# Identity products on TensorE in the opening steps of a fused transformer block

## The diff under test

A helper transposes the identity matrix (128x128, f32) n times into the first 128 columns of the bank that later collects the projection; nothing reads these results, and the projection's first matmul overwrites them. 110 of them are put in seven places: 20 as soon as the constants are ready, 26 after the first turned context, 10 ahead of the first K and V, 8 ahead of the turned V, 12 ahead of the first queries, then 4 and 20 ahead of the first two steps' scores, and 10 ahead of the first turned probabilities. They wait for nothing but the constants and their place in TensorE's order.

```diff
+                def keep_clock(n):
+                    for _ in range(n):
+                        pe.transpose(wo_bank[:, 0:P], ident[:, :], ident[:, :])
+
                 def step(b0, r):
                     nb, npar, ok = ahead(b0, r, 1)
+                    if at(b0, r, -1):
+                        keep_clock(4)
+                    if at(b0, r, 0):
+                        keep_clock(20)
                     if there(b0, r + 1):
                         scores(b0, r + 1)
...
+                    if at(b0, r, 0):
+                        keep_clock(10)
                     if there(b0, r):
                         pT(b0, r, 0)
...
                 pe.wait_ge(const_done, CONSTS)
+                keep_clock(20)
                 cT(0, 0)
+                keep_clock(26)
                 xT(0)
                 pe.wait_ge(w_low, WKV + 1)
+                keep_clock(10)
                 kv(0)
+                keep_clock(8)
                 v(0)
+                keep_clock(12)
                 pe.wait_ge(w_low, WQ + 1)
                 loop(pe, step)
```

## What the kernel has to compute

```python
# x, ctx: 16 batches x 256 tokens x 256 features, f32; 16 heads of 64, one shared K and V head
x = x + tanh(g_xattn[0]) * multi_query_attention(layernorm(x), ctx, Wq, Wk, Wv, Wo)   # causal
x = x + tanh(g_ffn[0])   * (gelu((layernorm(x) @ U1) @ V1 + b1) @ U2 @ V2 + b2)
x = x + tanh(g_xattn[1]) * single_head_attention(layernorm(x), ctx, Wq1, Wk1, Wv1)
x = x + tanh(g_ffn[1])   * ternary_swiglu(layernorm(x), w_gate, w_up, w_down)
```

## The kernel as it stood

| what | value |
|---|---|
| time, median of three runs | 895.77 us |
| profiled execution: its own time, its span | 893.78 us, 892.0 us |
| TensorE busy in the span | 842.3 us, 94% |
| TensorE busy from 50 to 400 us | 100% in every stretch read |
| TensorE busy by stretch: 0 to 10, 10 to 15, 15 to 20, 20 to 25 us | 1.08, 2.73, 3.58, 4.46 us |
| the next: 25 to 30, 30 to 35, 35 to 40, 40 to 45 us | 3.06, 4.21, 5.00, 5.00 us |
| granted clock 25 to 30 and 30 to 35 us; other stretches of the first 100 us | 0.82 and 0.84; 1.00 |
| VectorE's low part of the query weights (WqL) | starts 13.86, takes 2.29 us |

### Its profile

The page is one execution under the profiler, slowest core; times in us unless marked ns, Lnnn a source line. Parts: engine busy times, 40 slices in busy tenths (PEclk is TensorE's granted clock), DMA queues, the critical chain, the costliest instruction groups (busy, mean ns, idle before and its releaser), DMA issues. The chain is left out here.

```text
span 892.0 us, 22719 instructions
## 1 busy us (share of the span) xinstructions
PE 842.3 (94%) x6802; PEld 709.1 (79%) x6818; DVE 606.7 (68%) x2172; ACT 639.5 (72%) x1785; POOL 474.9 (53%) x973
## 2 busy tenths in 40 slices
PE   4899999999999999999999999989899998898887
PEld 3799888888998888899898886657798895566665
DVE  2566666666666666666666866676777776988885
ACT  3677777887777777887778778755444446888886
POOL 1655455355535545553555633385355555777771
PEclk9999999999999999999999999999999999999999
DMA  8410110111011011101003200000222210011011
GB/s 205 132 45 6 48 47 0 47 47 47 0 47 47 7 40 47 47 0 47 24 12 107 96 1 1 1 1 1 72 72 71 71 48 1 15 35 36 25 37 48
DMA packets 31410, 37.45 MB, mean 42 GB/s; under 512 B 6016, under 2 KB 22528, under 8 KB 31360
## 3 DMA queue, kind: packets, MB, share of 16 engines
q1 hardware_dynamic: 31072, 36.85, 12.8%
q10 hardware_dynamic: 288, 0.00, 0.0%
HBM read 24.26 MB, written 12.58 MB: 41 GB/s over the span
## 5 line engine op out<-in xcount | busy, mean ns | idle before, releaser
L545 POOL TENSOR_SCALAR probs<-probs,rowinv 128x128 f32<-128x128 f32 x256 | 96.2, 376 | 159.3 <-DVE rowinv L930 157.8
L704 ACT ACTIVATE probs<-probs,negmax 128x256 f32<-128x256 f32 x256 | 127.6, 498 | 0.0
L546 POOL TENSOR_SCALAR probs<-probs,rowinv 128x256 f32<-128x256 f32 x256 | 122.7, 479 | 0.0
L1280 PE MATMUL banks<-ident,probs 128*128 128x128 f32 x768 | 106.7, 274 | 0.8 <-POOL probs L546 0.7
L924 DVE CUSTOM_DVE_ANT_0 probs<-banks,mask 128x256 f32<-128x256 f32 x256 | 107.4, 419 | 0.0
L1267 PE MATMUL banks<-k_sb,q_sb 64*128 64x256 f32 (+1 forms) x1024 | 103.2, 342 | 2.7 <-ACT q_sb L695 1.9
L930 DVE RECIPROCAL rowinv<-rowsum 128x4 f32<-128x4 f32 x128 | 22.4, 175 | 119.0 <-ACT probs L704 118.9
L702 ACT ACTIVATE probs<-probs,negmax 128x128 f32<-128x128 f32 x256 | 100.6, 393 | 2.2 <-DVE negmax L924 2.1
L1267 PEld LDWEIGHTS banks<-k_sb,q_sb 64*128 64x128 f32 x1024 | 87.0, 190 | 17.6 <-issue 11.6
L1294 PE MATMUL banks<-probsT,v_sb 128*64 128x256 f32 (+1 forms) x1024 | 97.3, 332 | 0.0
L922 DVE CUSTOM_DVE_ANT_0 probs<-banks,mask 128x128 f32<-128x128 f32 x256 | 73.3, 286 | 28.4 <-PE banks L1267 28.2
(11 more groups left out here) (237 smaller groups left out, 2360.0 us busy)
## 6 DMA issues: line engine op xcount, KB each, us to landing
x_all<-in_x_dram SPq DMA_DIRECT2D x16, 256.0 KB, 2.9
ctx_sb<-in_ctx_dram SPq DMA_DIRECT2D x16, 256.0 KB, 3.1
ctx_turned_high<-cTH SPq DMA_DIRECT2D x16, 256.0 KB, 2.4
ctx_turned_low<-cTL SPq DMA_DIRECT2D x16, 256.0 KB, 2.6
acH<-ctx_turned_high SPq DMA_DIRECT2D x16, 256.0 KB, 2.7
acL<-ctx_turned_low SPq DMA_DIRECT2D x16, 256.0 KB, 2.9
out_dram<-x_all SPq DMA_DIRECT2D x16, 256.0 KB, 2.1
raw<-in_L_xattn_W_q_dram SPq DMA_DIRECT2D x1, 1024.0 KB, 7.8
```

The lines of the kernel that those rows point to most:

```text
L545: pool.tensor_scalar(probs[:, r, 0:P], probs[:, r, 0:P], rowinv[:, r, 0:1], 1.0, ALU.mult, ALU.mult)
L546: pool.tensor_scalar(probs[:, r, P:BLK], probs[:, r, P:BLK], rowinv[:, r, 1:2], 1.0, ALU.mult, ALU.mult).then_inc(norm_done, 1)
L704: act.activation(probs[:, r, P:BLK], probs[:, r, P:BLK], ACT.Exp, bias=negmax[:, r, 1:2], scale=-1.0, accum_out=rowsum[:, r, 1:2]).then_in ...
L1280: i = pe.transpose(pT_bank[h][:, n * P:(n + 1) * P], probs[:, r, c:c + P], ident[:, :])
```

## Expected

TensorE bounds from about 34 us, GpSimd's chain before it. Faster first queries (1.35 us) and their earlier start (0.5 us), together 1.9 us, less 0.2 us for a low clock, leave 1.7 us: 894.0 us, range 891.9 to 895.5 us.

## Measured

About level: a run takes 0.23% less time than it did.

The changed kernel takes 894.08 us in the median of 14 runs (891.12 to 895.31), beside 896.03 us for the kernel before in 14 runs (892.97 to 897.09). The ratio is 0.9977 with a 95% interval of 0.9966 to 0.9988, a gain of 0.12% to 0.34%. Predicted were 894.0 us.

The account below looks back on a forecast made before the run.

Parts of the forecast that it names:

- GpSimd's chain: Opening: GpSimd works nearly without a gap from WoL at 22.32 to its last division at 33.64; TensorE's next queries follow at 34.00.
- faster scores only lengthen a wait: Opening: whatever faster scores win beyond the earlier end of the first queries ends in a longer wait for GpSimd.
- 1.35 us for the first queries at full clock: First twelve query matmuls: 2.94 us until copied out, against 1.59 us for the same twelve at 34.00, gains 1.35 us.
- 0.5 us for the start of the first queries: Faster turns, K and V let the first queries start earlier, limited by query weights' low part and twelve identities; estimated 0.5 us.
- 0.2 us taken off for a clock that is low again when TensorE goes on: After a new wait of about 2 us for the probabilities, a low clock could give back part of 1.35 us; 0.2 us deducted.
- a shift of the moment from which TensorE is busy without a break reaches the end of the kernel whole: From about 34 us TensorE bounds the first attention without a break; reaching that moment earlier should shift the kernel's end equally.
- The way to slower: Opening identities at 0.27 us each end near 15.5 us, turned input 5 us late, kernel 901 us; slower by over 0.3%: 0.04.

## Review

### Why the prediction was right, and which of its steps was not

The main cause: TensorE's clock is up when the first queries come, so they are done about 2 us sooner, and this is handed on through ScalarE and GpSimd, without loss, to TensorE's next queries, shortly before TensorE begins to work without a break. The copy of the first queries starts at 17.59 us (17.68 in a second trace of the changed kernel) instead of 19.85 (19.57 and 19.38 in two further traces of the kernel before), GpSimd's low part of the output weights at 20.07 instead of 22.32 (22.05 and 21.86), and TensorE's queries behind the first step's divisions at 31.78 instead of 34.00 (33.96 and 33.76). With the whole change and 2.40 us more work on GpSimd these queries came at 34.44, and the kernel was 0.13% slower than the kernel before (0.04% to 0.22%). With only the 34 late identities, those ahead of the first two steps' scores and of the first turned probabilities, the scores were faster and the time the same, 895.14 beside 895.17 us. With only the 76 early ones, ahead of the first queries, the time was within the noise that of the whole change on the same chip, 894.29 and 894.80 us beside 896.19 for the kernel before.

- That GpSimd's chain (the low part of the output weights, the second layernorm, the first divisions) and not TensorE binds the end of the opening, and that faster scores only lengthen a wait: right, shown by the runs with more work on GpSimd and with the late identities alone.
- 1.35 us for the first queries at full clock: the order is right and the size 0.1 too large, as the forecast set their time up to the copy against later queries' time up to TensorE's next product. Up to their copy they took 17.59 - 15.89 = 1.70 us instead of 19.85 - 16.91 = 2.94, so 1.24 us were gained.
- 0.5 us for the start of the first queries: they started 1.02 us earlier, 0.27 us of which was an input that landed earlier in that execution, so about 0.75 us. (In the two traces of the kernel before with the input at the same time they started 0.75 and 0.72 us later.) The two together make 2.0 us, where 1.85 had been summed up.
- 0.2 us taken off for a clock that is low again when TensorE goes on: this is the step that failed, in its size and in its place. In one trace of the changed kernel the clock held through the opening's end and fell near 592 us instead, which cost 1.52 us. In another it fell at the opening's end, and the next queries took 2.77 us instead of 1.60, a loss of 1.17 us. In these two traces the term was 1.2 to 1.5 us.
- The sum held by luck in this term, because a second reading was off the other way. The prediction took the one trace of the kernel before for the usual case, with these queries at full pace (1.59 us). In the two further traces they took 2.81 and 2.62 us, so there the kernel before pays 1.0 to 1.2 us of the same kind. Loss stands against loss, and what is left is the earlier end of the first queries, about 2 us, beside a measured gain of 1.95 us in the median. This balance is argued from five traces and was not tried by itself.
- That a shift of the moment from which TensorE is busy without a break reaches the end of the kernel whole: not quite. In the first pair of traces a lead of 2.20 us at 41 us had become 1.74 at 499 us, by small steps and with TensorE busy throughout up to 400 us at least. Between the second trace of the changed kernel and the first of the kernel before nothing was lost on that way (0.73 and 0.72 us). The cause stays open.
- The way to slower, identities that run at the slow pace and outlast the waits, did not come about at the size feared, 5 us. In the first trace of the changed kernel the first 20 took 3.80 us, 0.19 us each, the next 26 took 3.00 us, 0.12 us each, and were done 0.5 us before the normalised input that TensorE turns next was ready. With the early identities alone the clock came up later: the first 20 took 4.53 us, the 26 took 3.46 and 3.40 and outlasted the wait by about 0.5 us, and the first queries started at 16.36 and 16.31 us instead of 15.89.

One more thing stays open. Of the ten traces, eight have a granted clock below 1.00 somewhere between 25 and 38 us and 1.00 from 585 to 600 us; the other two (the first of the whole change, and the late identities alone) have it the other way round. All ten fall near 640 and 752 us as well. Why a clock that holds in the opening falls near 592 us was not tried. It means that in these traces the late identities moved a loss rather than removed it. It need not be so in every execution: four of the 25 timed executions of the changed kernel show a mean granted clock of 0.998 and took 891.1 to 891.3 us, while its two traces show 0.994; none of the four was traced.

### What to carry to other kernels

Filling TensorE's waits pays where TensorE's pace there is handed on to the engine that binds; follow the chain from the faster instruction to the end of the stretch, and leave out the fillers behind which another engine is waited for. Busy time is no measure of it: TensorE's rose from 842.3 to 852.7 us in the page, while the span stayed; the durations of the identities add up to 14.8 us. For a change of 2 us, take more than one trace of the kernel before, as three traces of it differed by 1.3 us in span (892.0, 893.3 and 892.8 us).

### What the runs showed of the hardware that was not expected

The clock differs between executions of one program. In the kernel before, the first scores took 2.93 us in one trace and 1.58 us in two others, and the queries at 34 us 1.59, 2.81 and 2.62 us. The Trainium skill says of the window by which the clock's activity monitor judges TensorE, on its page "TensorE: Matmul & The Clock Gate" in the part "The HAM clock gate (the "warmup" mystery)", that "it doesn't reset when your kernel starts"; the three traces, one program with its slow stretches in different places, fit that. Identity transposes into an unused bank were enough to bring the clock up, though not always at the same moment: in all six traces that begin with 20 and 26 of them the turns of the normalised input took 0.60 to 0.66 us instead of 1.11, but the turns of the context ahead of it took 0.66 and 0.77 us in two of the six and 1.06 in the other four, beside 1.08 without them. Short waits were enough to lose it: in the trace with only these 46, after 1.50 and 1.25 us without work on TensorE, the first queries ran at half pace, while with the waits filled down to 0.41 and 0.38 us they did not.
